# Row products in pairs of 64-row tiles, and the output projection in pieces over the last group

### What is the reference?

```python
xn = layernorm(x)
# attention: head width 16, 8 of it standard and 8 low-rank, Q and K exchanged in the low part where w_rec > 0.1
scores = einsum('bhqd,bhkd->bhqk', Qf, Kf) / sqrt(16)
probs = softmax(where(causal, scores, -inf))
att = einsum('bhqk,bhkd->bhqd', probs, V) -> (B, T, C) @ W_proj.T
# mixture: top 2 of 8 experts by a softmax router, silu(x @ gate) * (x @ up) @ down
return x + att + ffn
```

### What does the change do?

The query and key stacks of a row product are cut to the 48 rows of the head, at row 0 or row 64, which makes it a product of a 64-row tile; two units are issued together, one with even heads and one with odd heads, their matmuls taking turns between the two tiles. A unit of two heads now holds heads h and h + 2 instead of h and h + 1. The two banks of a pair are waited for together. The lists of row products are dealt out in twos. The projection is split by (b, group) and issued over units 0 to 10 of the last group by the list PIECES, between the unit's scores and the value products of the unit before; the last group's outputs count on a semaphore of their own.

```diff
--- before.py
+++ after.py
@@ -55,7 +55,7 @@
         for k0 in range(0, n, HALF):
             w = min(HALF, n - k0)
             if w <= HALF // 2:
-                out += [(qt, k0, w, w, k0 // HALF, (h, h + 1)) for h in range(0, GH, 2)]
+                out += [(qt, k0, w, w, k0 // HALF, (h, h + GH // 2)) for h in range(GH // 2)]
             else:
                 out += [(qt, k0, w, w, k0 // HALF, (h,)) for h in range(GH)]
     return out
@@ -79,6 +79,11 @@
 NATT = len(ATTU)
 MIXU = [(e, hf) for e in range(E) for hf in range(T // HALF)]
 HALF_ENDS = [max(i for i, u in enumerate(ATTU) if u[0] == hf) for hf in range(T // HALF)]
+
+
+def in_pairs(ranges):
+
+    return [range(2 * r.start, 2 * r.stop) for r in ranges]
 
 
 def spread(items, slots):
@@ -103,6 +108,10 @@
     return n // NATT * sum(map(len, ENTRY_HEADS)) + sum(map(len, ENTRY_HEADS[:n % NATT]))
 
 
+PIECES = [[(0, 0), (0, 1)], [(0, 2)], [(1, 0)], [(1, 1)], [(1, 2), (2, 0)], [(2, 1)], [(2, 2)],
+          [(0, 3), (1, 3)], [(3, 0)], [(3, 1)], [(3, 2)], []]
+
+
 def half_of(n):
 
     return n // NATT * (T // HALF) + ATTU[n % NATT][0]
@@ -125,18 +134,19 @@
 
 
 def thirds(items):
-    items, n = list(items), len(items)
-    return [items[n * k // 3:n * (k + 1) // 3] for k in range(3)]
-
-
-MAX_COST = [64 + len(u[5]) * u[3] for u in MAXU]
+    items = list(items)
+    n = len(items) // 2
+    return [items[2 * (n * k // 3):2 * (n * (k + 1) // 3)] for k in range(3)]
+
+
+MAX_COST = [64 + len(u[5]) * u[3] for u in MAXU[::2]]
 
 
 MIX_FIRST = 3
 TAIL = 3
-MIX_MAX = [range(0)] * MIX_FIRST + spread(MAX_COST, [1] * (len(MIXU) - TAIL - MIX_FIRST))
+MIX_MAX = [range(0)] * MIX_FIRST + in_pairs(spread(MAX_COST, [1] * (len(MIXU) - TAIL - MIX_FIRST)))
 ATT_SLOTS = [u[3] + 128 for u in ATTU]
-ATT_MAX = spread(MAX_COST, ATT_SLOTS[-TAIL:] + ATT_SLOTS[:-TAIL])
+ATT_MAX = in_pairs(spread(MAX_COST, ATT_SLOTS[-TAIL:] + ATT_SLOTS[:-TAIL]))
 
 
 def slot_maxima(g, i):
@@ -274,7 +284,7 @@
         max_mm, max_used, mx_done, negm_done = (sem(n) for n in ("max_mm", "max_used", "mx_done", "negm_done"))
         st_mm, p_done, pv_mm, o_out = (sem(n) for n in ("st_mm", "p_done", "pv_mm", "o_out"))
         o_turn, o_step, o_done = sem("o_turn"), sem("o_step"), sem("o_done")
-        kept = sem("kept")
+        kept, last_done = sem("kept"), sem("last_done")
         proj_mm, out_done, out_in = sem("proj_mm"), sem("out_done"), sem("out_in")
 
 
@@ -908,7 +918,7 @@
                 nc.vector.transpose(onrm[b][:, :], ohl[:, :].bitcast(F32)).then_inc(o_step, 1)
                 if m >= 2 * G - 2:
                     dve.wait_ge(o_step, 5 * m + 5)
-                    nc.vector.tensor_copy(o_s[m // 2][:, cols], onrm[b][:, :]).then_inc(o_done, 1)
+                    nc.vector.tensor_copy(o_s[m // 2][:, cols], onrm[b][:, :]).then_inc(last_done, 1)
                 while maxima:
                     meanwhile()
 
@@ -1005,16 +1015,22 @@
 
             def row_scores(g, i):
 
-                qt, k0, wc, w, piece, heads = MAXU[i]
                 if i == 0:
                     pe.wait_ge(stack_in[g], 16 * STACK_DMAS)
-                before = MAX_BANK[g * NMAX + i][1]
-                if before >= 1:
-                    pe.wait_ge(max_used, before)
-                for j, hh in enumerate(heads):
-                    ins = nc.tensor.matmul(max_bank(g, i)[:, j * wc:(j + 1) * wc], qst[g % 3][:, slot(hh), qt * P:(qt + 1) * P],
-                                           kst[g % 3][:, hh // 2, k0:k0 + wc], start=True, stop=True)
-                ins.then_inc(max_mm, 1)
+                for j in (i, i + 1):
+                    before = MAX_BANK[g * NMAX + j][1]
+                    if before >= 1:
+                        pe.wait_ge(max_used, before)
+                qt, k0, wc, w, piece, first = MAXU[i]
+                for n in range(len(first)):
+                    for j in (i, i + 1):
+                        hh = MAXU[j][5][n]
+                        rows = slice(hh % 2 * HEADROWS, hh % 2 * HEADROWS + STK)
+                        ins = nc.tensor.matmul(max_bank(g, j)[:, n * wc:(n + 1) * wc],
+                                               qst[g % 3][rows, slot(hh), qt * P:(qt + 1) * P],
+                                               kst[g % 3][rows, hh // 2, k0:k0 + wc], start=True, stop=True)
+                        if n == len(first) - 1:
+                            ins.then_inc(max_mm, 1)
 
             def turn_max(g):
 
@@ -1061,16 +1077,16 @@
                 if f == 1:
                     pe.wait_ge(prep_lo, lows(len(PREP) - 1))
                     pe.wait_ge(prep_hi, len(PREP))
-                for gi in parts[0]:
+                for gi in parts[0][::2]:
                     row_scores(*gi)
                 gate_or_up(f, UPB, C, up_used, up_mm)
-                for gi in parts[1]:
+                for gi in parts[1][::2]:
                     row_scores(*gi)
                 if f >= 2:
                     down(f - 2)
                 if f == len(MIXU) - 1:
                     down(f - 1)
-                for gi in parts[2]:
+                for gi in parts[2][::2]:
                     row_scores(*gi)
             down(len(MIXU) - 1)
 
@@ -1113,7 +1129,10 @@
                     pe.wait_ge(max_used, G * NMAX)
                 if b == 3 and groups[0] == 0:
                     pe.wait_ge(out_done, 1)
-                pe.wait_ge(o_done, 2 * groups[-1] + b // 2 + 1)
+                if groups[-1] == G - 1:
+                    pe.wait_ge(last_done, b // 2 + 1)
+                else:
+                    pe.wait_ge(o_done, 2 * groups[-1] + b // 2 + 1)
                 for g in groups:
                     for tt in (2 * b, 2 * b + 1):
                         for z in range(2):
@@ -1127,21 +1146,21 @@
             for g in range(G):
                 pe.wait_ge(row_in[g], 16 * ROW_DMAS)
                 for i in range(NATT):
-                    todo = slot_maxima(g, i)
+                    todo = slot_maxima(g, i)[::2]
                     turning = i > 0 and turns(g, i - 1)
                     for e in range(len(ENTRY_HEADS[i])):
                         scores(g, i, e)
                         if turning and e == 1:
                             turn_max(g + 1)
-                        if todo and (e or not turning):
+                        if todo and e % 2:
                             row_scores(*todo.pop(0))
                     for gi in todo:
                         row_scores(*gi)
+                    if g == G - 1:
+                        for b, of in PIECES[i]:
+                            project(b, [of])
                     if g or i:
                         values(*divmod(g * NATT + i - 1, NATT))
-                    if g == G - 1 and NATT - 5 <= i < NATT - 1:
-                        b = i - (NATT - 5)
-                        project(b, range(G if b < 2 else G - 1))
             values(G - 1, NATT - 1)
             still = identf[:, :].bitcast(BF16)
             for _ in range(22):
```

### What did one profiled run look like?

The page is one execution under the profiler, slowest core; times in us unless marked ns, Lnnn a source line. Parts: engine busy times, 40 slices in busy tenths (PEclk is TensorE's granted clock), DMA queues, the critical chain, the costliest instruction groups (busy, mean ns, idle before and its releaser), DMA issues.

```text
span 256.1 us, 4016 instructions
## 1 busy us (share of the span) xinstructions
PE 235.9 (92%) x1359; PEld 155.6 (61%) x1359; DVE 174.3 (68%) x515; ACT 115.4 (45%) x235; POOL 126.0 (49%) x171
## 2 busy tenths in 40 slices
PE   8679999999999999999879999999999999889981
PEld 3249876778788888787545555545555443337641
DVE  2895764477776777885959898899889970252043
ACT  2138844220221302000446756667566679773530
POOL 8169962947585576744652606635016440641000
PEclk9959999999999999999999999999999999999998
DMA  6913049978941202100069001970000000001102
GB/s 183 411 33 159 0 81 227 259 143 122 172 155 42 60 30 76 45 1 3 1 101 134 10 8 15 140 95 3 5 3 0 0 4 5 0 0 44 41 4 83
DMA packets 6982, 18.55 MB, mean 72 GB/s; under 512 B 1704, under 2 KB 2216, under 8 KB 6064
## 3 DMA queue, kind: packets, MB, share of 16 engines
q1 hardware_dynamic: 6368, 17.57, 30.2%
q10 hardware_dynamic: 592, 0.71, 0.9%
HBM read 10.77 MB, written 1.08 MB: 46 GB/s over the span
## 4 chain that ended last, share of the span: by engine, by line
PE 48%; DVE 20%; POOL 11%; ACT 8%; issue 6%; DMA 4%; SPq 2%; DVEq 0%; ACTq 0%
PE banks L1104 10%; PE banks L1037 10%; PE banks L1015 9%; PE banks L1087 7%; DVE banks L818 6%; ACT prob L618 5%; PE banks L1049 4%; DVE mx L813 4%; PE banks L1120 3%; DMA xs<-in_x 2%; POOL act_t L464 2%; PE banks L997 2%; SPq L319 2%; DMA cwb<-cw_scratch 2%; POOL gate_up_lo L447 1%
## 5 line engine op out<-in xcount | busy, mean ns | idle before, releaser
L618 ACT ACTIVATE prob<-banks 128x512 f32<-128x512 f32 (+2 forms) x160 | 77.0, 559 | 45.0 <-PE banks L1087 44.8
L1015 PE MATMUL banks<-k_stack,q_stack 128*128 128x512 f32 (+3 forms) x192 | 62.5, 358 | 2.4 <-DVE mx L813 0.8
L818 DVE CUSTOM_DVE_ANT_0 banks<-banks,mask_w 128x128 f32<-128x128 f32 (+3 forms) x128 | 59.5, 511 | 1.9 <-PE banks L1015 1.5
L1087 PE MATMUL banks<-q_stack,k_stack 128*128 128x512 f32 (+2 forms) x160 | 58.7, 404 | 0.2 <-DVE xs L864 0.2
L479 POOL TENSOR_SCALAR_AFFINE_SELECT prob<-prob 128x256 f32<-128x256 f32 x64 | 25.2, 407 | 53.1 <-ACT prob L618 52.4
L1087 PEld LDWEIGHTS banks<-q_stack,k_stack 128*128 128x128 f32 x160 | 28.7, 188 | 29.7 <-ACT prob L618 20.7
L1104 PE MATMUL banks<-prob,v_aug 128*32 128x512 f32 (+3 forms) x384 | 40.9, 497 | 4.8 <-issue 1.8
L813 DVE TENSOR_REDUCE mx<-banks 128x1 f32<-128x512 f32 x64 | 41.6, 683 | 5.5 <-PE banks L1015 5.3
L1015 PEld LDWEIGHTS banks<-k_stack,q_stack 128*128 128x128 f32 x192 | 34.4, 188 | 13.3 <-DVE mx L818 5.6
L469 POOL TENSOR_TENSOR act_lo<-act_t,act_hi 128x512 fp32r<-128x512 f32 x15 | 19.3, 1288 | 27.2 <-DVE act_hi L801 27.2
L600 ACT ACTIVATE act_t<-banks 128x512 f32<-128x512 f32 x16 | 9.6, 598 | 46.8 <-PE banks L1037 46.7
(11 more groups left out here) (152 smaller groups left out, 334.8 us busy)
## 6 DMA issues: line engine op xcount, KB each, us to landing
cwb<-cw_scratch SPq DMA_DIRECT2D x16, 256.0 KB, 4.0
eraw<-in_w_exp SPq DMA_DIRECT2D x4, 768.0 KB, 7.7
q_stack<-qT_hi SPq DMA_DIRECT2D x16, 128.0 KB, 4.5
k_stack<-kT_hi SPq DMA_DIRECT2D x16, 128.0 KB, 5.2
xs<-in_x SPq DMA_DIRECT2D x1, 1024.0 KB, 4.7
q_stack<-qT_lo SPq DMA_DIRECT2D x8, 128.0 KB, 5.1
k_stack<-kT_lo SPq DMA_DIRECT2D x8, 128.0 KB, 5.3
xs<-in_x SPq DMA_DIRECT2D x3, 256.0 KB, 5.0
```

The lines of the kernel that those rows point to most:

```text
L618: nc.scalar.activation(prob[n % 3][:, heads[0]:heads[-1] + 1, 0:w], STB[s % 4][:, 0:len(heads) * w].rearrange("p (h q) -> p h q", h=len(he ...
L818: ins = nc.vector.tensor_tensor_reduce(src, src, mask_w[:, HALF - w:HALF], 1.0, MASKED, ALU.add, ALU.max, mx[g % 2][:, piece, slot(hh), qt ...
L1015: ins = nc.tensor.matmul(max_bank(g, i)[:, j * wc:(j + 1) * wc], qst[g % 3][:, slot(hh), qt * P:(qt + 1) * P], kst[g % 3][:, hh // 2, k0:k ...
L1087: nc.tensor.matmul(STB[s % 4][:, 0:len(heads) * w].rearrange("p (h q) -> p h q", h=len(heads)), kst[g % 3][:, heads[0] // 2, kt * P:(kt + ...
```

### How long did it take before?

| | before |
|---|---|
| median of 3 runs | 258.76 us (258.72 to 259.56) |
| the profiled execution's time | 257.98 us |
| its span in the trace | 256.1 us |
| TensorE busy | 235.9 us (92%) |
| VectorE busy | 174.3 us (68%) |
| ScalarE busy | 115.4 us (45%) |
| GpSimd busy | 126.0 us (49%) |
| row products, TensorE (line 1015) | 192 matmuls, 62.5 us busy |

### What was expected?

It took TensorE and VectorE as both nearly full in the first three attention groups (77.41 and 70.88 of 79.00 us). 258.8 - 2.7 (projection) + 0 (pairs) = 256.1 us, range 252.5 to 260.0.

### Did it help?

Slower: a run takes 5.5% more time than it did.

| | before | after |
|---|---|---|
| median, 4 runs each | 258.74 us | 273.42 us (271.24 to 274.67) |
| ratio | | 1.055, interval 1.051 to 1.059 |
| the profiled execution's time | 257.98 us | 273.38 us |
| its span in the trace | 256.1 us | 271.6 us |
| row products, TensorE busy | 62.5 us | 40.0 us |

The change makes the kernel 5.5% slower, although the row products keep TensorE busy for 22 us less.

A forecast was written before the change was run, and what follows sets the result against it.

The forecast's parts named there:

- projection in pieces: Last attention group: 36 of 56 projection matmuls move into TensorE's idle gaps in the first seven units; 2.7 us saved.
- row products in pairs: Attention and mixture: two 64-row tiles side by side, against two form changes and bank waits; counted as zero.
- The price of the tile form: Row-product pairs: 0.10 us a form change, 0.20 us a pair; between 0.03 us saved and 0.1 us lost each.
- a few waits: Row-product pairs: each needs two free banks of three (two in the mixture), costing some waits; counted within the zero.
- allows no more than 8 us: First three attention groups: VectorE, busy 70.88 of 79.00 us, limits any gain there to 8 us.
- The way to the other side: 80 pairs lose 0.1 us each, 8 us, if form changes cost more or tiles don't overlap: 264 us; slower 0.17.

### Why was the prediction wrong?

The prediction was 256.1 us, 252.5 to 260.0, with a gain of 2.7 us from the projection in pieces and nothing from the row products in pairs. The kernel took 273.42 us against 258.74 us.

**The projection in pieces: right.** The forecast was that 36 of 56 projection matmuls move ahead of the value products in the first seven units of the last group, partly into gaps, and that 2.7 us are saved. With this part alone the kernel took 256.01 us against 259.12 us, 3.1 us saved (1.1 to 4.1 by the interval). In five traces with the pieces, set against the trace before, 2.6 or 2.7 us are won over the stretch that they touch.

**The price of the tile form: mis-sized, and not the main cause.** The forecast read 0.10 us for each change of form from the step into the new form alone, 0.20 us for the two changes of a pair, and expected a pair to end between 0.03 us gained and 0.1 us lost. The same products with either form show that a change also delays the product behind the first one in the new form by another 0.10 us: from the product ahead of a pair to the second product behind it are 0.97 us with 64-row tiles and 0.82 us with full rows. So the two changes cost 0.4 us, the tiles running side by side win back 0.23 us, and a pair of 512 columns loses about 0.16 us. But with the row products put back on 128 rows and still issued in pairs, the time lost in the mixture and in the attention at full clock fell by only 0.7 us: TensorE waited for banks in place of changing form (13.0 us idle ahead of row products, 11.5 with the 64-row tiles). That run took 267.26 us, 6.2 us less than the kernel after; nearly all of the rest lay where the clock falls.

**The failed step: "a few waits", counted as zero.** The prediction said that a pair needs two free banks of three (two in the mixture), and put no price on it. This is the main cause of the measured outcome: two row products issued together, with too few banks between TensorE and VectorE, cost about 10 of the 14.7 us. In the program's order the scores and value products stand behind the pair. So while the pair waits for its second bank, which takes VectorE about 0.65 us to empty, they wait too; then VectorE runs dry while TensorE works them off. TensorE's idle time just ahead of row products rose from 2.4 to 11.5 us, VectorE's ahead of its reductions from 7.4 to 25.7 us. Two runs show it, both started from the kernel after with the gap at the start of the attention filled by matmuls without use (266.57 us). With the row products put back to one at a time on 128 rows it took 254.52 us: 12.1 us less, of which the form of the tiles explains under 1 us by the stretches above. With the pairs and their 64-row tiles kept, and four banks in place of three for the row products of the attention, the loss over two groups of attention shrank from 6.1 to 0.6 us, which shows that there it is the banks. For the mixture, which has two banks, only the first of these runs speaks: the 4 us lost there were gone with it. The statement that VectorE "allows no more than 8 us" looked only at what could be gained: 90% busy also meant little slack for VectorE to wait, and a schedule that hands over two banks at once uses it up. The Trainium skill, "TensorEngine Tiling (Array Packing)", PSUM Bottleneck, says that tiling speeds up TensorE but not the emptying of its banks; the trace agrees, as VectorE's two reductions took 59.5 and 41.6 us before and 59.8 and 41.2 us after.

**Not foreseen: the clock.** The prediction had no term for TensorE's clock. Ahead of the first value products TensorE idles 1.87 us (1.83 us before), and in the kernel after the granted clock is at half, 1.2 GHz, for nearly all of 133.5 to 150.4 us, 0.52 on average. With 16 small matmuls, whose results nothing uses, in that gap the clock stayed at 1.00 there and the time fell from 273.42 to 266.57 us. So the dip costs 6.9 us, though the gap that goes ahead of it is as long as in the kernel before.

The sum by the runs: from the kernel before to the one with the pieces alone -3.1 us (259.12 to 256.01), from there to the kernel with the row products in pairs and the gap filled +10.6 us (to 266.57), and from there to the kernel after +6.9 us (to 273.42). That makes +14.4 us, for the 14.7 us measured. The steps lead from one kernel to the next, so that they add up is no test; each is only as good as its pair of runs. The 10.6 us are a little low for the pairs, as the kernel with the pieces alone has a short dip of its clock itself.

**The way to the other side** was named with 264 us: that the form costs about 0.2 us more a pair than read, or that the tiles don't overlap. The first came true, 0.4 in place of 0.2 us for the two changes; the second didn't, they overlap. But that price isn't what made the kernel slower, as the 0.7 us of the run with full rows show; the loss came from the banks and the clock, which neither side had.

What stays open: why the dip comes in this kernel in every run (mean clocks 0.955 to 0.964 in four) and lasts 17 us. With 128-row products in pairs the profiled run was back at the full clock by 140 us, and the lag grew by 3.6 us there (1.3 with the gap filled); with the projection in pieces alone the profiled run had a short dip too, at 0.76 and 0.81 in the stretches from 128 to 136 us, and between units 0 and 8 of the first group its lag grew by 1.5 us. A long gap ahead isn't needed: with each unit of a pair waiting for its own bank, one run had a second stretch at half clock, from 184.6 to 198.2 us, with no gap over 0.5 us in the 35 us ahead of it. The 64-row form seems to hold the clock down longer, but no run tells the form itself from the slower pace round it. How the mixture's 4.5 us divide between the pair's two banks and the changed order of the parts wasn't tried.

### What carries over to other kernels?

Before two products are issued together to save time on one engine, count the banks. With three banks for two at a time, the engine that empties them has at most one full bank, 0.65 us of work here, when the next pair is let in, and the engine that fills them can't go on before that. One product behind each score was worth 12 us over pairs here, though in pairs the row products kept TensorE busy for 22 us less. When two engines are each at 90% or more, price every wait that a change adds; the busy time that it removes is worth nothing if the other engine can't take the work at that moment. To price a change of tile form, measure to the second start behind it, as half of its cost shows only there. And two changes made together need to be timed apart: one half here is a gain of 3.1 us that the other half hid.

### What did the runs show of the hardware that was not expected?

- Two 64-row tiles run side by side: from the start of a pair of 512 columns to the product behind it are 0.43 us, and of 384 columns 0.37 us. But the product ahead of the pair then takes 0.32 in place of 0.23 us, and the one behind it (256 columns) 0.22 in place of 0.12 us. So a lone pair among 128-row products loses by it: 0.97 against 0.82 us over the four products.
- A gap of 1.9 us on TensorE was followed by 17 us at half clock in one kernel, one of 1.5 us by some 7 us (0.61 and 0.54 over eight) in the same kernel with 128-row products, and one of 1.8 us by none in the profile of the kernel before. TensorE was busy 4.00 us of 4.00 in each of the stretches from 136 to 148 us in the kernel after, and the clock stayed at 0.50. Filling the gap with 16 small matmuls kept it at 1.00 there. In one run of the kernel in which each unit of a pair waits for its own bank the clock was at 0.50 from 184.6 to 198.2 us as well, with TensorE busy all that time and no gap over 0.5 us in the 35 us ahead.
